# Row tile 0's attention weights first: exponentials reordered, its mask in four pieces, small sums moved

## Chip, cores and metric

One Trainium2 chip, 8 cores. Every core runs the same program on its own 256 of 2048 token rows (two row tiles of 128). The metric is the device time of the slowest core in microseconds; shown is the median of several executions.

## What is computed

The reference is a macaron layer: half a mixture-of-experts FFN, attention that keeps only large weights, half an FFN again. The attention, cut to what matters:

```python
scores = einsum('btd,bsd->bts', x, x) * scale
probs = softmax(scores, axis=-1)
vacuum_mask = probs < THRESH                       # 0.01
vac_sum = where(vacuum_mask, probs, 0.0).sum(-1, keepdims=True)
casimir = einsum('btd,od->bto', broadcast_to(vac_sum, (B, T, D)), W)
sparse_probs = where(vacuum_mask, 0.0, probs)
sparse_probs = sparse_probs / (sparse_probs.sum(-1, keepdims=True) + 1e-09)
return einsum('bts,bsd->btd', sparse_probs, x) + casimir * 0.01
```

All in float32, with D = 128, T = 1024 and x (2, 1024, 128). In the layer it is `x = x + attn(layernorm(x))`, between two `x = x + 0.5 * ffn(layernorm(x))`.

## The kernel before

A core computes the first FFN for all 1024 tokens of its batch (8 tiles of 128), then attention and the second FFN for its own two tiles only, `q` = 0 and 1. Each engine has its program written out by hand in its order; semaphores count what is done, and an engine stops at its next wait whatever stands behind it. There is no planner: the order of calls is the schedule.

The attention stage, which the change touches:

- Keys come in three parts (`PARTS`): part 0 is keys 0 to 511, part 1 is 512 to 767, part END is 768 to 1023. `normed_T` (L548) transposes the normalised tiles of a part on TensorE into PSUM, and `aT_copy` (L767) copies them to SBUF on ScalarE.
- `scores(c, q)` (L562) multiplies own tile q with part c, in `SCORE_ORDER`: (0,0), (0,1), (1,0), (END,0), (1,1), (END,1). `exp(c, q)` (L771) takes the exponential on ScalarE with the row sum as a second output (`Z_part`). Its order on ScalarE is mirrored by `EXP_ORDER` (L321), from which waits get their counts.
- On VectorE `early_sum` (L1137) and `threshold` (L1143) make 0.01 of the row sum; `keep(q, i)` (L1149) compares and multiplies one piece of the row (`PIECES`, L87: 256, 256 and 512 keys for tile 0, two of 512 for tile 1) and gives its sum. `full_sum` (L1157) makes the whole sum Z and 1/Z, `kept_sums` (L1164) the share of dropped weights and the reciprocal of the kept sum, `attention_vacuum` (L1178) adds the share times the row sums of W to X, `attention_out` (L1184) the attended rows. `att_small[q]` counts the small ones.
- TensorE transposes each kept piece (`kept_T`, L571) into the PSUM bank that `piece_ps` (L335) names, ScalarE copies it (`keptT_copy`, L776), TensorE multiplies it with the normalised rows (`attend`, L579). One 128-key step of `attend` is two instructions in the trace, one of `kept_T` is one. `keep_warm` (L590) issues products of zeros that nobody reads.
- Then `own_norm_start(q)` (L1191), POOL's `rstd` (L875) and VectorE's `normalise` give the own tile for the second FFN; `x_T` (L492) transposes it (tile 0 ahead of the last product of tile 1), VectorE copies it, `own_ups` (L416) begins.

VectorE's order in this stage before, from L1296 on:

```python
early_sum(0); threshold(0); keep(0, 0); keep(0, 1); early_sum(1)
keep(0, 2); threshold(1); full_sum(0); keep(1, 0); kept_sums(0)
attention_vacuum(0); keep(1, 1); full_sum(1); attention_out(0)
own_norm_start(0); kept_sums(1); normalise(own tile 0)
attention_vacuum(1); first_own_copy(); attention_out(1)
```

SyncE and the DMA queues have no part in this stage.

Of the kernel before, what the change touches and what calls it, by code (L numbers as in the profile page):

```python
# [11 lines left out]
P = 128  # L12
# [22 lines left out]
def build(nc, data, out):  # L35
# [50 lines left out]

    PIECES = [[(0, N // 4), (N // 4, N // 2), (N // 2, N)], [(0, N // 2), (N // 2, N)]]  # L87
    assert D == P and E == 4 and HT == 4 and NBUF == 4 and OT == 2 and NT == 8
# [6 lines left out]

    WARM_FOR_MASK, WARM_FOR_COPY = 5, 2

# [28 lines left out]
    with ExitStack() as ctx:  # L126
        def sb(name, shape, dt=F32):
            return ctx.enter_context(nc.sbuf_tensor(name, shape, dt))
# [29 lines left out]
        c_exp, c_sum, y_shift = sb("c_exp", [P, E]), sb("c_sum", [P, 1]), sb("y_shift", [P, E])  # L158
        w_sum_all = sb("w_sum_all", [P, D])
        warm = sb("warm", [P, GW], F32R)  # L160
# [8 lines left out]
        class Norm:  # L169
# [31 lines left out]
        keptT = sb("keptT", [P, OT, N])  # L201
        Z_part, kept_part = sb("Z_part", [P, OT, NPART]), sb("kept_part", [P, OT, NPART])
        Z_early, Z, Z_thresh, kept_sum, inv_Z, vac, vac_share, den, inv_den = (
            sb(n, [P, OT]) for n in ("Z_early", "Z", "Z_thresh", "kept_sum", "inv_Z", "vac", "vac_share", "den", "inv_den"))

# [114 lines left out]
        SCORE_ORDER = [(0, q) for q in range(OT)] + [(c, q) for q in range(OT) for c in range(1, NPART)]  # L320
        EXP_ORDER = [(0, 0), (0, 1), (1, 0), (END, 0), (1, 1), (END, 1)]  # L321

# [12 lines left out]
        def piece_ps(q, i):  # L335
            u = piece_count(q, i) - 1
            first, end = PIECES[q][i]
            return (h_ps[:, u, :] if u < NBUF else y_ps[:, 1, :])[:, 0:end - first]

# [46 lines left out]
        def _(pe):  # L386
# [265 lines left out]
            kept_T(0, 2)  # L652
            attend(0, 1)
            kept_T(1, 0)
            attend(0, 2)
            kept_T(1, 1)
# [29 lines left out]
        def _(act):  # L686
# [89 lines left out]
            def keptT_copy(q, i):  # L776
                act.wait_ge(keptT_ps, piece_count(q, i))
                first, end = PIECES[q][i]
                copy(keptT[:, q, first:end], piece_ps(q, i)).then_inc(keptT_done, 1)
# [45 lines left out]
            aT_copy(1)  # L825
            exp(0, 1)
            aT_copy(END)
            exp(1, 0)
            exp(END, 0)
            exp(1, 1)  # L830
            exp(END, 1)
            for q in range(OT):
                for i in range(len(PIECES[q])):
                    keptT_copy(q, i)
            load_gelu_table()
# [78 lines left out]
        def _(dve):  # L914
# [218 lines left out]
            def W_row_sum_copy():  # L1133
                dve.wait_ge(w_sum_ps, 1)
                ve.tensor_scalar(w_sum_all[:], y_ps[:, 2, 0:D], 0.01, None, ALU.mult).then_inc(w_sum_done, 1)

# [27 lines left out]
            def kept_sums(q):  # L1164

                one = slice(q, q + 1)
                dve.wait_ge(kept_done, piece_count(q, len(PIECES[q]) - 1))
                ve.tensor_reduce(kept_sum[:, one], kept_part[:, q, 0:len(PIECES[q])], AX.X, ALU.add).then_inc(att_small[q], 1)
                dve.wait_ge(att_small[q], 3)
                ve.tensor_tensor(vac[:, one], Z[:, one], kept_sum[:, one], ALU.subtract).then_inc(att_small[q], 1)  # L1170
                ve.scalar_tensor_tensor(out=den[:, one], in0=Z[:, one], scalar=SUM_EPS, in1=kept_sum[:, one],
                                        op0=ALU.mult, op1=ALU.add).then_inc(att_small[q], 1)
                dve.wait_ge(att_small[q], 4)
                ve.tensor_tensor(vac_share[:, one], vac[:, one], inv_Z[:, one], ALU.mult).then_inc(att_small[q], 1)
                dve.wait_ge(att_small[q], 5)
                ve.reciprocal(inv_den[:, one], den[:, one]).then_inc(att_small[q], 1)

            def attention_vacuum(q):  # L1178
                dve.wait_ge(w_sum_done, 1)
                dve.wait_ge(att_small[q], 6)  # L1180
                ve.scalar_tensor_tensor(out=X[:, q, :], in0=w_sum_all[:], scalar=vac_share[:, q:q + 1], in1=X[:, q, :],
                                        op0=ALU.mult, op1=ALU.add).then_inc(att_vac, 1)

            def attention_out(q):  # L1184
                dve.wait_ge(att_vac, q + 1)
                dve.wait_ge(att_small[q], 7)
                dve.wait_ge(att_ps_done, q + 1)
                ve.scalar_tensor_tensor(out=X[:, q, :], in0=att_ps(q), scalar=inv_den[:, q:q + 1], in1=X[:, q, :],
                                        op0=ALU.mult, op1=ALU.add).then_inc(att_out, 1)
# [111 lines left out]
            early_sum(1)  # L1301
            keep(0, 2)
            threshold(1)
            full_sum(0)
            keep(1, 0)
            kept_sums(0)
            attention_vacuum(0)
            keep(1, 1)
            full_sum(1)
            attention_out(0)  # L1310
            own_norm_start(0)
            kept_sums(1)
            normalise(ffn_norm, ffn_normed, OWN_PART + 1, 0, 1)
# [62 lines left out]
```

## Time and profile before

| | |
|---|---|
| median of 3 runs | 91.12 us (91.01 to 91.2) |
| profiled execution, its own time | 92.05 us |
| its span, slowest core (5) | 90.3 us |
| spans of the other cores | 88.5 to 89.3 us |
| busy: TensorE, VectorE, ScalarE | 84.5, 65.9, 58.8 us |
| attention stage, core 5 | about 61 to 73 us of the span |

The profile is one execution. Its rows give start and duration in us from the start of the span, the engine (PE is TensorE, PEld its weight loads, DVE VectorE, ACT ScalarE, POOL GpSimd), the line, the operation with its output and inputs, and in brackets how long the engine had been idle and for whom. A wait shows as that idle time; an instruction's own wait count is not printed.

### The profile page before, as it was taken

What the parts mean: (1) busy time and instruction counts of PE and PEld (TensorE: products, weight loads), DVE (VectorE), ACT (ScalarE), POOL (GpSimd) and SP (SyncE); (2) the same over time, 40 slices, a digit from 0 to 9 for tenths busy, and PEclk for the clock granted to TensorE, in tenths of its full rate; (3) what the DMA queues carried; (4) which work ended last, traced back from release to release, by engine and by line L of the source; (5) the groups of instructions that cost most, each with busy time, mean ns of one, the idle gap of its engine ahead of it and who ended that gap; (6) DMA issues with size and microseconds to landing.
All of it is one profiled execution on the core that took longest, in us unless ns stands there. A gap on an engine that the chain in (4) does not pass through costs nothing.

```text
span 90.3 us, 1511 instructions; the slowest of 8 cores (88.5 to 90.3 us)
## 1 busy us (share of the span) xinstructions
PE 84.5 (94%) x498; PEld 71.8 (80%) x498; DVE 65.9 (73%) x225; ACT 58.8 (65%) x127; POOL 20.6 (23%) x33
## 2 busy tenths in 40 slices
PE   3999769999999999999999999999999999999990
PEld 3769568866878887877888899995679979999980
DVE  2375057979999898799998978998289871894241
ACT  0733299886979769696868664846875557839210
POOL 5060054280000068583241002207000201000000
PEclk9999999999999999999999999999999999999999
DMA  0979670004720004720000000000000000000001
GB/s 10 269 182 239 193 267 37 0 1 61 305 116 4 0 0 65 305 102 0 0 0 7 0 0 0 0 0 0 0 0 11 0 0 0 0 7 0 0 0 58
DMA packets 2719, 5.05 MB, mean 56 GB/s; under 512 B 536, under 2 KB 1432, under 8 KB 2456
## 3 DMA queue, kind: packets, MB, share of 16 engines
q1 hardware_dynamic: 2136, 4.56, 17.6%
q10 hardware_dynamic: 576, 0.41, 1.5%
q8 instruction: 4, 0.07, 0.3%
q14 instruction: 3, 0.02, 0.1%
HBM read 4.80 MB, written 0.16 MB: 55 GB/s over the span
## 4 chain that ended last, share of the span: by engine, by line
PE 74%; DMA 11%; DVE 7%; ACT 3%; SPq 1%; issue 1%
DMA w_raw<-data 11%; PE h_ps L413 9%; PE h_ps L407 8%; PE h_ps L410 8%; PE y_ps L448 8%; PE y_ps L487 7%; PE y_ps L489 6%; PE y_ps L488 6%; PE y_ps L484 4%; PE h_ps L427 3%; PE y_ps L586 2%; PE h_ps L576 2%; PE prep_ps L586 2%; DVE X L1108 2%; ACT expS L773 1%; DVE aN L930 1%
## 5 line engine op out<-in xcount | busy, mean ns | idle before, releaser
L1046 DVE TENSOR_TENSOR h_lo<-h_ps,h_hi 128x512 fp32r<-128x512 f32 x24 | 16.4, 684 | 2.2 <-ACT h_ps L711 1.9
L707 ACT ACTIVATE h_hi<-h_ps,w_in_sb 128x512 fp32r<-128x512 f32 x19 | 13.1, 691 | 6.0 <-PE h_ps L413 5.6
L711 ACT ACTIVATE h_ps<-h_ps,w_in_sb 128x512 f32<-128x512 f32 x24 | 15.8, 659 | 0.8 <-PE h_ps L413 0.8
L407 PE MATMUL h_ps<-xT_hi,w_hi 128*128 128x512 f32 (+1 forms) x40 | 14.8, 371 | 0.0
L413 PE MATMUL h_ps<-xT_lo,w_hi 128*128 128x512 f32 (+1 forms) x40 | 14.3, 356 | 0.0
L711 ACT ACTIVATE h_full<-h_ps,w_in_sb 128x256 f32<-128x256 f32 x26 | 10.5, 474 | 5.4 <-PE h_ps L413 5.4
L410 PE MATMUL h_ps<-xT_hi,w_lo 128*128 128x512 f32 (+1 forms) x40 | 13.9, 348 | 0.0
L448 PE MATMUL y_ps<-w_raw,h_full 128*128 128x128 f32 x88 | 11.0, 276 | 0.0
L448 PEld LDWEIGHTS y_ps<-w_raw,h_full 128*128 128x128 f32 x88 | 10.4, 192 | 0.1
L487 PE MATMUL y_ps<-h_hi,w_lo 128*128 128x512 f32 x24 | 9.9, 412 | 0.2 <-issue 0.2
L489 PE MATMUL y_ps<-h_hi,w_hi 128*128 128x512 f32 x24 | 9.5, 395 | 0.0
L488 PE MATMUL y_ps<-h_lo,w_hi 128*128 128x512 f32 x24 | 9.5, 395 | 0.0
L413 PEld LDWEIGHTS h_ps<-xT_lo,w_hi 128*128 128x128 f32 x40 | 7.5, 188 | 1.8 <-DVE xT_lo L951 0.7
L407 PEld LDWEIGHTS h_ps<-xT_hi,w_hi 128*128 128x128 f32 x40 | 7.5, 188 | 1.6 <-ACT xT_hi L688 0.4
L410 PEld LDWEIGHTS h_ps<-xT_hi,w_lo 128*128 128x128 f32 x40 | 7.5, 188 | 1.2
L860 POOL TENSOR_TENSOR w_lo<-w_in_sb,w_hi 128x512 fp32r<-128x512 f32 x3 | 3.9, 1285 | 18.5 <-DVE y_sum L1060 12.5
L878 POOL TENSOR_TENSOR ffn_rstd<-ffn_mean_var,neg_half 128x2 f32<-128x2 f32 (+2 forms) x5 | 3.7, 734 | 15.0 <-DVE ffn_mean_var L924 15.0
L598 PE MATMUL h_ps<-warm 128*128 128x512 f32 x13 | 5.3, 577 | 1.5 <-DVE warm L1197 1.5
L1108 DVE SCALAR_TENSOR_TENSOR X<-y_ps,row_gates,X 128x128 f32<-128x128 f32 x11 | 3.4, 344 | 4.0 <-PE y_ps L448 3.8
L865 POOL TENSOR_TENSOR w_lo<-w_raw,w_hi 128x512 fp32r<-128x512 f32 x4 | 5.1, 1290 | 2.9 <-DVE ffn_normed L930 2.5
L878 POOL TENSOR_TENSOR att_rstd<-att_mean_var,neg_half 128x1 f32<-128x1 f32 (+2 forms) x4 | 2.8, 705 | 12.3 <-DVE att_mean_var L924 12.3
L487 PEld LDWEIGHTS y_ps<-h_hi,w_lo 128*128 128x128 f32 x24 | 4.5, 188 | 1.3 <-issue 0.6
(159 smaller groups left out, 166.9 us busy)
## 6 DMA issues: line engine op xcount, KB each, us to landing
gate_all<-gate_dram SPq DMA_DIRECT2D x2, 1024.0 KB, 5.2
w_raw<-data SPq DMA_DIRECT2D x4, 256.0 KB, 10.3
w_in_sb<-data SPq DMA_DIRECT2D x3, 256.0 KB, 10.5
X<-data SPq DMA_DIRECT2D x2, 128.0 KB, 3.1
X<-data SPq DMA_DIRECT2D x1, 256.0 KB, 10.0
w_in_sb<-data ACTq DMA_DIRECT2D x1, 136.0 KB, 3.6
w_in_sb<-data ACTq DMA_DIRECT2D x1, 128.0 KB, 3.1
const_in<-data ACTq DMA_DIRECT2D x1, 70.0 KB, 9.7
```

What stands on the lines that cost most here:

```text
L407: mm(ps, hi, hi_x, start=True, stop=False)
L410: mm(ps, lo, hi_x, start=False, stop=False)
L413: last = mm(ps, hi, lo_x, start=False, stop=True)
L448: last = mm(rows_ps(share, t), h_full[:, u % NBUF, i * n + t * P:i * n + (t + 1) * P], w2_raw[:, k, :], start=(k % HT == 0 and (t == 0 or ...
L487: mm(ps, w2_lo[:, k, :], hi, start=start, stop=False)
L488: mm(ps, w2_hi[:, k, :], lo, start=False, stop=False)
L489: last = mm(ps, w2_hi[:, k, :], hi, start=False, stop=stop)
L598: mm(h_ps[:, NBUF - 1, :], warm[:, 0:P], warm[:], start=True, stop=True)
L707: nc.scalar.activation(h_hi[:, b, cols], h_ps[:, b, cols], ACT.Gelu, bias=b1_col[:, k:k + 1])
L711: last = nc.scalar.activation(full[:, b, cols], h_ps[:, b, cols], ACT.Gelu, bias=b1_col[:, k:k + 1])
L878: gp.tensor_tensor(norm.rstd[:, t], norm.mean_var[:, t, 1], neg_half[:, t], ALU.pow).then_inc(norm.rstd_done, 1)
L1046: ve.tensor_tensor(h_lo[:, b, :], h_ps[:, b, :], h_hi[:, b, :], ALU.subtract).then_inc(h_lo_done, 1)
```

## The change

`PIECES` of tile 0 become four of 256 keys. ScalarE does all exponentials of tile 0, then those of tile 1, the last of which comes behind the copy of the first transposed piece. TensorE's order follows the four pieces, and 2 warm products instead of 5 stand ahead of the first. `piece_ps` puts the sixth piece into bank 0 of `y_ps`. VectorE does `full_sum(0)` ahead of `threshold(1)`, and `full_sum(1)` behind `own_norm_start(0)`. The share of dropped weights is made in one instruction, kept_sum / Z - 1, and so negative; the row sums of W are negated to match, and the counts of `att_small` fall by one.

```diff
--- before.py
+++ after.py
@@ -84,7 +84,7 @@
     X_PARTS += [(t, 1) for t in range(OT)]
     PARTS_OF_CHUNK = [2, OWN_PART, len(X_PARTS)]
 
-    PIECES = [[(0, N // 4), (N // 4, N // 2), (N // 2, N)], [(0, N // 2), (N // 2, N)]]
+    PIECES = [[(i * N // 4, (i + 1) * N // 4) for i in range(4)], [(0, N // 2), (N // 2, N)]]
     assert D == P and E == 4 and HT == 4 and NBUF == 4 and OT == 2 and NT == 8
     assert FFN1_UNITS == 32 and OWN_SHARE == 9 and LAST_SHARE % YBUF == 0
 
@@ -93,7 +93,7 @@
     ADDS_OF_FIRST = 4
 
 
-    WARM_FOR_MASK, WARM_FOR_COPY = 5, 2
+    WARM_FOR_MASK, WARM_FOR_COPY = 2, 2
 
     OWN_EARLY = 3
     OWN_AHEAD = 2
@@ -156,7 +156,7 @@
         before = sb("before", [P, E, E])
         neg_mean_rstd = sb("neg_mean_rstd", [P, OT])
         c_exp, c_sum, y_shift = sb("c_exp", [P, E]), sb("c_sum", [P, 1]), sb("y_shift", [P, E])
-        w_sum_all = sb("w_sum_all", [P, D])
+        neg_w_sum = sb("neg_w_sum", [P, D])
         warm = sb("warm", [P, GW], F32R)
         table_warm, exp_warm = sb("table_warm", [P, 1]), sb("exp_warm", [P, 1])
 
@@ -199,9 +199,9 @@
 
         expS, kept = sb("expS", [P, OT, N]), sb("kept", [P, OT, N])
         keptT = sb("keptT", [P, OT, N])
-        Z_part, kept_part = sb("Z_part", [P, OT, NPART]), sb("kept_part", [P, OT, NPART])
-        Z_early, Z, Z_thresh, kept_sum, inv_Z, vac, vac_share, den, inv_den = (
-            sb(n, [P, OT]) for n in ("Z_early", "Z", "Z_thresh", "kept_sum", "inv_Z", "vac", "vac_share", "den", "inv_den"))
+        Z_part, kept_part = sb("Z_part", [P, OT, NPART]), sb("kept_part", [P, OT, len(PIECES[0])])
+        Z_early, Z, Z_thresh, kept_sum, inv_Z, neg_vac_share, den, inv_den = (
+            sb(n, [P, OT]) for n in ("Z_early", "Z", "Z_thresh", "kept_sum", "inv_Z", "neg_vac_share", "den", "inv_den"))
 
         h_ps = ctx.enter_context(nc.psum_tensor("h_ps", [P, NBUF, GW], F32))
         y_ps = ctx.enter_context(nc.psum_tensor("y_ps", [P, YBUF, GW], F32))
@@ -318,7 +318,7 @@
             return bank[:, 0:PARTS[c][1] * P]
 
         SCORE_ORDER = [(0, q) for q in range(OT)] + [(c, q) for q in range(OT) for c in range(1, NPART)]
-        EXP_ORDER = [(0, 0), (0, 1), (1, 0), (END, 0), (1, 1), (END, 1)]
+        EXP_ORDER = [(c, q) for q in range(OT) for c in range(NPART)]
 
         def scored(c, q):
 
@@ -335,7 +335,7 @@
         def piece_ps(q, i):
             u = piece_count(q, i) - 1
             first, end = PIECES[q][i]
-            return (h_ps[:, u, :] if u < NBUF else y_ps[:, 1, :])[:, 0:end - first]
+            return (h_ps[:, u, :] if u < NBUF else y_ps[:, NBUF + 1 - u, :])[:, 0:end - first]
 
         ALL_PIECES = sum(len(p) for p in PIECES)
 
@@ -651,8 +651,10 @@
             attend(0, 0)
             kept_T(0, 2)
             attend(0, 1)
+            kept_T(0, 3)
+            attend(0, 2)
             kept_T(1, 0)
-            attend(0, 2)
+            attend(0, 3)
             kept_T(1, 1)
             attend(1, 0)
             attend(1, 1, N // 2, N - P)
@@ -823,15 +825,17 @@
             normalise_part1()
             exp(0, 0)
             aT_copy(1)
-            exp(0, 1)
             aT_copy(END)
             exp(1, 0)
             exp(END, 0)
+            exp(0, 1)
             exp(1, 1)
+            keptT_copy(0, 0)
             exp(END, 1)
-            for q in range(OT):
-                for i in range(len(PIECES[q])):
-                    keptT_copy(q, i)
+            for i in range(1, len(PIECES[0])):
+                keptT_copy(0, i)
+            for i in range(len(PIECES[1])):
+                keptT_copy(1, i)
             load_gelu_table()
             for u in range(OWN_AHEAD):
                 early_gelu(FFN1_UNITS + u, 0)
@@ -1132,7 +1136,7 @@
 
             def W_row_sum_copy():
                 dve.wait_ge(w_sum_ps, 1)
-                ve.tensor_scalar(w_sum_all[:], y_ps[:, 2, 0:D], 0.01, None, ALU.mult).then_inc(w_sum_done, 1)
+                ve.tensor_scalar(neg_w_sum[:], y_ps[:, 2, 0:D], -0.01, None, ALU.mult).then_inc(w_sum_done, 1)
 
             def early_sum(q):
 
@@ -1167,23 +1171,22 @@
                 dve.wait_ge(kept_done, piece_count(q, len(PIECES[q]) - 1))
                 ve.tensor_reduce(kept_sum[:, one], kept_part[:, q, 0:len(PIECES[q])], AX.X, ALU.add).then_inc(att_small[q], 1)
                 dve.wait_ge(att_small[q], 3)
-                ve.tensor_tensor(vac[:, one], Z[:, one], kept_sum[:, one], ALU.subtract).then_inc(att_small[q], 1)
+                ve.tensor_scalar(neg_vac_share[:, one], kept_sum[:, one], inv_Z[:, one], 1.0, ALU.mult,
+                                 ALU.subtract).then_inc(att_small[q], 1)
                 ve.scalar_tensor_tensor(out=den[:, one], in0=Z[:, one], scalar=SUM_EPS, in1=kept_sum[:, one],
                                         op0=ALU.mult, op1=ALU.add).then_inc(att_small[q], 1)
-                dve.wait_ge(att_small[q], 4)
-                ve.tensor_tensor(vac_share[:, one], vac[:, one], inv_Z[:, one], ALU.mult).then_inc(att_small[q], 1)
                 dve.wait_ge(att_small[q], 5)
                 ve.reciprocal(inv_den[:, one], den[:, one]).then_inc(att_small[q], 1)
 
             def attention_vacuum(q):
                 dve.wait_ge(w_sum_done, 1)
-                dve.wait_ge(att_small[q], 6)
-                ve.scalar_tensor_tensor(out=X[:, q, :], in0=w_sum_all[:], scalar=vac_share[:, q:q + 1], in1=X[:, q, :],
+                dve.wait_ge(att_small[q], 4)
+                ve.scalar_tensor_tensor(out=X[:, q, :], in0=neg_w_sum[:], scalar=neg_vac_share[:, q:q + 1], in1=X[:, q, :],
                                         op0=ALU.mult, op1=ALU.add).then_inc(att_vac, 1)
 
             def attention_out(q):
                 dve.wait_ge(att_vac, q + 1)
-                dve.wait_ge(att_small[q], 7)
+                dve.wait_ge(att_small[q], 6)
                 dve.wait_ge(att_ps_done, q + 1)
                 ve.scalar_tensor_tensor(out=X[:, q, :], in0=att_ps(q), scalar=inv_den[:, q:q + 1], in1=X[:, q, :],
                                         op0=ALU.mult, op1=ALU.add).then_inc(att_out, 1)
@@ -1300,15 +1303,16 @@
             keep(0, 1)
             early_sum(1)
             keep(0, 2)
+            keep(0, 3)
+            full_sum(0)
             threshold(1)
-            full_sum(0)
             keep(1, 0)
             kept_sums(0)
             attention_vacuum(0)
             keep(1, 1)
-            full_sum(1)
             attention_out(0)
             own_norm_start(0)
+            full_sum(1)
             kept_sums(1)
             normalise(ffn_norm, ffn_normed, OWN_PART + 1, 0, 1)
             attention_vacuum(1)
```

## Rows read from the trace of the kernel before

**Rows 1.** The page: span, granted clock in 40 slices, chain by engine

```profile
span 90.3 us, 1511 instructions; the slowest of 8 cores (88.5 to 90.3 us)
...
PEclk9999999999999999999999999999999999999999
...
PE 74%; DMA 11%; DVE 7%; ACT 3%; SPq 1%; issue 1%
```

**Rows 2.** The chain that ended last, attention stage: start, us, engine and line

```profile
66.07 0.59 PE y_ps L593 x5
...
69.57 0.96 PE y_ps L586 x8
70.53 0.53 PE y_ps L576 x4
71.06 1.62 PE prep_ps L586 x14
72.69 0.30 PE y_ps L500
```

**Rows 3.** Timeline, ScalarE and TensorE from the copy of part 1 on

```profile
63.22 0.39 ACT L688 ACTIVATE aT<-y_ps 128x256 f32<-128x256 f32 x1
63.25 0.38 PE L559 MATMUL y_ps<-ident,aN 128*128 128x128 f32 x2
...
63.50 0.59 ACT L773 ACTIVATE expS<-h_ps 128x512 f32<-128x512 f32 x1
...
63.66 0.70 PE L569 MATMUL h_ps<-aT 128*128 128x256 f32 x2
...
64.07 0.39 ACT L688 ACTIVATE aT<-y_ps 128x256 f32<-128x256 f32 x1
64.40 0.38 ACT L773 ACTIVATE expS<-h_ps 128x256 f32<-128x256 f32 x1
...
64.51 0.70 PE L569 MATMUL y_ps<-aT 128*128 128x256 f32 x2 [0.15 <-ACT aT L688]
...
65.25 0.38 ACT L773 ACTIVATE expS<-y_ps 128x256 f32<-128x256 f32 x1 [0.38 <-PE y_ps L569]
...
66.11 0.39 ACT L773 ACTIVATE expS<-prep_ps 128x256 f32<-128x256 f32 x1
```

**Rows 4.** Timeline, VectorE: thresholds, masks, a small sum, `attention_out(0)`

```profile
65.83 0.21 DVE L1146 TENSOR_SCALAR Z_thresh<-Z_part,Z_early 128x1 f32<-128x1 f32 x1 [0.77 <-ACT expS L773]
...
66.08 0.48 DVE L1153 SCALAR_TENSOR_TENSOR kept<-expS,Z_thresh 128x256 f32<-128x256 f32 x1
...
66.49 0.48 DVE L1153 SCALAR_TENSOR_TENSOR kept<-expS,Z_thresh 128x256 f32<-128x256 f32 x1
...
66.97 0.74 DVE L1153 SCALAR_TENSOR_TENSOR kept<-expS,Z_thresh 128x512 f32<-128x512 f32 x1
...
67.64 0.21 DVE L1146 TENSOR_SCALAR Z_thresh<-Z_part,Z_early 128x1 f32<-128x1 f32 x1
...
68.03 0.73 DVE L1153 SCALAR_TENSOR_TENSOR kept<-expS,Z_thresh 128x512 f32<-128x512 f32 x1
...
69.06 0.16 DVE L1174 TENSOR_TENSOR vac_share<-vac,inv_Z 128x1 f32<-128x1 f32 x1
...
69.60 0.75 DVE L1153 SCALAR_TENSOR_TENSOR kept<-expS,Z_thresh 128x512 f32<-128x512 f32 x1
...
70.67 0.35 DVE L1188 SCALAR_TENSOR_TENSOR X<-y_ps,inv_den,X 128x128 f32<-128x128 f32 x1
```

**Rows 5.** Timeline: copies, last product loads, `x_T`'s load, first own Gelus

```profile
67.10 0.79 ACT L688 ACTIVATE keptT<-h_ps 128x256 f32<-128x256 f32 x2 [0.52 <-PE h_ps L576]
...
70.79 1.70 PEld L586 LDWEIGHTS prep_ps<-aN,keptT 128*128 128x128 f32 x14
...
72.64 0.14 PEld L500 LDWEIGHTS y_ps<-ident,ffn_normed 128*128 128x128 f32 x1 [0.15 <-DVE ffn_normed L930]
...
74.11 1.14 ACT L724 ACTIVATE h_full<-h_ps,w_in_sb 128x128 f32<-128x128 f32 x4 [0.90 <-PE h_ps L427]
```

## The prediction

> **What bounds the kernel now.** I read the page first. Its first line gives the span (90.3 us, core 5; the other cores lie down to 88.5), and the line of the chain that ended last gives TensorE 74% of it: nearly everything is decided by what TensorE waits for and what it does [rows 1]. Then I read that chain in order of time over the attention stage: from the transposes of kept weights on it is an unbroken row of TensorE work to 72.69, where `x_T` turns the first own tile for the second FFN [rows 2]. After that TensorE is busy to the end, so what the change is worth is what it does to the start of that `x_T`. The timeline shows what the chain hides: the weight load of this `x_T` had been idle for 0.15 us, for VectorE's normalised tile [rows 5]. So two paths end there together: TensorE's 14 products of row tile 1 (loads done at 70.79 + 1.70 = 72.49), and VectorE's row from `attention_out(0)` at 70.67, which reaches `x_T` 72.64 - 70.67 = 1.97 later [rows 4, 5]. Both hang on VectorE's masks, these on ScalarE's exponentials, and these on one copy [rows 3]. A gain must pass through both paths.
>
> Below, "part 0/1/END" are the keys 0 to 511, 512 to 767, 768 to 1023; times are of core 5's span.
>
> **Step 1, exponentials reordered.** `exp(0,1)` (63.50) stood ahead of the copy of part END (64.07), though that copy's transposes were over at 63.25 + 0.38 = 63.63 and ScalarE was free of the copy before at 63.22 + 0.39 = 63.61 [rows 3]. With `exp(0,1)` moved back the copy starts at 63.67, 0.40 earlier. The scores of part END follow their copy by 0.44: 64.11, done at 64.81 (before 64.51 + 0.70 = 65.21); the scores ahead of them are done at 63.66 + 0.70 = 64.36. `exp(END,0)` starts at 64.85 and not 65.25. ScalarE is free then: `exp(1,0)` still starts at 64.40, bound by its scores, and one of 256 keys takes 0.43 from start to start (65.25 to 66.11 is two) [rows 3]. Gain **0.40**.
>
> **Step 2, row tile 0's masks.** `threshold(0)` follows at 65.43, the first mask at 65.68 [rows 4]. A 256-key mask takes 0.41 start to start (66.08 to 66.49), the 512-key one 0.67 (66.97 to 67.64), so the last piece in two costs 2 x 0.41 - 0.67 = **0.15** of VectorE. The masks start at 65.68, 66.09, then `early_sum(1)` (0.07), 66.57, 66.98, and end at 67.39. The wait of `early_sum(1)` for `exp(1,1)` holds nothing up: `exp(0,1)` starts at 65.28, `exp(1,1)` 0.57 later (63.50 to 64.07) at 65.85, its sum 0.43 on. Now `full_sum(0)` stands in front of `threshold(1)`. Before, threshold to mask took 0.39 with `full_sum(0)` between (67.64 to 68.03) and 0.25 without (65.83 to 66.08) [rows 4], and the threshold itself some 0.12; so `full_sum(0)` takes 0.27 and `threshold(1)` could go at 67.66.
>
> The Trainium skill ("VectorE: DVE Perf Modes", "The TRN2 errata") advises tiles of 512 elements or more because each SBUF instruction pays a fixed cost, and its table gives 58 cycles at 0.96 GHz, 0.06 us. By the table the split would cost 0.06 and the forecast would be 0.09 faster; the masks here show 0.15, and that is what the sum takes.
>
> **Step 3, the copy in front of `exp(END,1)`.** This is the wait that the change adds. `keptT_copy(0,0)` starts 1.02 after the first mask (66.08 to 67.10) [rows 4, 5]: 66.70. ScalarE is free from 66.28, so it stands 0.42 with `exp(END,1)` queued behind. Copy 0.40, `exp(END,1)` at 67.10 (before 66.11 [rows 3]), and the threshold is 0.58 after the start of its exponential (65.25 to 65.83): `threshold(1)` at 67.68. That ties with 67.66 of step 2, so the delayed exponential just hides behind the masks. `keep(1,0)` starts at 67.93, not 68.03: of 0.40, **0.10** is left. Queued behind `exp(END,1)` is also `keptT_copy(0,1)`: 67.53, done about 67.97, where TensorE wants it at 67.80, a stall of 0.17.
>
> **Step 4, small sums.** Between `keep(1,0)` and `keep(1,1)` lie 1.57 us [rows 4]. The negated share in one instruction drops one of four small ones (0.16 busy [rows 4]), and the vacuum update no longer waits for `inv_den`. Bounds 0 and 0.16; I take 0.09, as the dropped one partly overlapped its neighbours. `keep(1,1)` starts at 67.93 + 1.48 = 69.41, **0.19** earlier. `full_sum(1)` goes behind `own_norm_start(0)`: its two instructions then run while POOL works on the rstd, and I cost it at nothing; without that cover it would be up to 0.3 on the VectorE path.
>
> **Step 5, both paths to `x_T`.** TensorE: transposes of `kept(1,1)` and the 14 products shift by 0.19, loads done at 72.30; `x_T` no longer idles, so 72.64 becomes 72.30. VectorE: TensorE does the same 24 instructions between the first copy and the end of `attend(0,·)`, from 0.40 earlier, less the stall of 0.17; a wait for the one 512-key copy (some 0.1) goes, since the last copy of tile 0 is now 256 wide. So `attention_out(0)` is 0.23 to 0.33 earlier, and its `x_T` with it. I take **0.32** for the two: the gain is limited by whichever is later. Everything behind moves as one: ScalarE's table load starts after the last copy, 0.19 earlier, and ScalarE still waited 0.90 for the first own products before [rows 5]. No DMA is issued or passed in this stage.
>
> **Step 6, fewer warm matmuls.** The 5 in front of the masks took 0.59 in the chain [rows 2]; with 2 TensorE is done some 0.35 earlier and idles about 0.3 us until the first mask. With 5 they would have run to 66.24, just into the earlier transposes (66.2); the cut costs nothing if the clock stays up, and the page shows the granted clock at full in all slices [rows 1].
>
> **Sum.** 92.05 (span 90.3 and 1.75 around it) - 0.32 = 91.73 for the profiled execution. That one was 0.93 above the median of 91.12, by a core that came late into this stage; the stage's pattern is the same, so on the median 91.12 - 0.32 = **90.8**. Against 0.2% (0.18 us), about what a measurement of this kernel can tell from no change, that is a small but visible gain of 0.35%.
>
> **Rivals.**
> - *The lead is spent on the way (90.95 to 91.15; about no change).* `exp(END,1)` comes later than 67.10, for instance since the copy of part END or the first transposes gain less. If the 0.40 of step 1 fails wholly, `threshold(1)` is at 68.08, `keep(1,1)` at 69.81, loads done 72.70: +0.06 on `x_T`. For it: steps 2 and 3 tie within 0.02, and each later delay goes through in full. Against: the copy's inputs are ready at 63.63 by plain rows [rows 3]. Chance 0.19.
> - *More comes through (90.5 to 90.6).* If the split masks and the small sums cost less (fixed cost 0.06, dropped sum 0.16), both paths come 0.5 to 0.6 earlier. Against: the 0.41 and 0.67 are measured. Chance 0.1.
> - *TensorE's clock falls (slower).* The change takes 3 warm matmuls out and leaves short idle stretches around the first transposes. The rows show no stretch at the lower level of 1.2 GHz in the span, and before this point TensorE was busy at full clock [rows 1, 2]. If it fell, every us of TensorE work would take one more: the 14 products alone (1.62 in the chain [rows 2]) give +1.6, less the gain of 0.3: 92.4, and the whole chain from 66.2 up to 97. It decides once the stretch at 1.2 GHz holds more than 0.5 us of work. Chance 0.05. The Trainium skill ("TensorE: Matmul & The Clock Gate", "What's actually happening") says that "the default state is throttled, and activity releases the throttle", by which taking warm matmuls away is the thing to fear here.
> - A smaller loss (up to 91.4), from unpriced costs of the new order, say Exp and Copy taking turns on ScalarE: 0.06. The copies among the exponentials show none [rows 3].
>
> **Chances.** Forecast 0.60, its own range 90.6 to 90.95. Faster by over 0.2%: 0.60 + 0.10, and 0.01 of the first rival: 0.71. Within 0.2%: 0.18. Slower by over 0.2%: 0.05 + 0.06 = 0.11. The range 90.5 to 91.2 takes in both middle rivals and leaves out the clock and part of the small loss.
>
> **What would show it.** Right: `exp(END,0)` 0.4 earlier relative to the copy of part 1, `exp(END,1)` behind a copy, masks of tile 0 at 0.41, `keep(1,0)` about 0.1 and `keep(1,1)` about 0.2 earlier, no idle load in front of `x_T`, granted clock 1.0. Wrong: `threshold(1)` waiting long for ScalarE; `x_T` waiting for VectorE while TensorE had been free; transposes and products at twice their time.

## The result: 0.4% faster, and the profile after

Over 22 runs of each, the median fell from 91.16 to 90.74 us. The ratio is 0.9958 with a 95% interval of 0.9940 to 0.9976, so the gain is 0.38 us (0.0042 x 91.16), between 0.22 and 0.55. The ratio leaves out one execution of the changed kernel, of 92.66 us, in which one core ran 2 us longer than the rest. Forecast were 0.32 us less and 90.8 us.

The page of the changed kernel has TensorE at full granted clock throughout, as before [rows 1]:

```profile
span 89.5 us, 1506 instructions; the slowest of 8 cores (88.1 to 89.5 us)
...
PEclk9999999999999999999999999999999999999999
```

Its profiled core is core 3; before it was core 5. Where a core stands in time when it comes to the attention stage differs between cores and runs, so times of day can't be subtracted. I measure from one event in front of the change, the start of ScalarE's copy of key part 1: 63.22 before [rows 3], 62.80 here. All distances below are from there. On all eight cores of each of the twelve kernels profiled here they are the same within 0.02 us.

The timeline of the changed kernel, attention stage:

```profile
62.80 0.82 ACT L690 ACTIVATE aT<-y_ps 128x256 f32<-128x256 f32 x2
...
64.41 0.38 ACT L775 ACTIVATE expS<-y_ps 128x256 f32<-128x256 f32 x1
...
65.24 0.48 DVE L1157 SCALAR_TENSOR_TENSOR kept<-expS,Z_thresh 128x256 f32<-128x256 f32 x1
...
66.26 0.38 ACT L690 ACTIVATE keptT<-h_ps 128x256 f32<-128x256 f32 x1 [0.43 <-PE h_ps L576]
...
66.55 0.38 ACT L775 ACTIVATE expS<-prep_ps 128x256 f32<-128x256 f32 x1
...
67.21 0.21 DVE L1150 TENSOR_SCALAR Z_thresh<-Z_part,Z_early 128x1 f32<-128x1 f32 x1
...
67.46 0.75 DVE L1157 SCALAR_TENSOR_TENSOR kept<-expS,Z_thresh 128x512 f32<-128x512 f32 x1
...
68.99 0.75 DVE L1157 SCALAR_TENSOR_TENSOR kept<-expS,Z_thresh 128x512 f32<-128x512 f32 x1
...
69.84 0.35 DVE L1191 SCALAR_TENSOR_TENSOR X<-y_ps,inv_den,X 128x128 f32<-128x128 f32 x1
70.19 1.70 PEld L586 LDWEIGHTS prep_ps<-aN,keptT 128*128 128x128 f32 x14
...
71.46 0.33 DVE L934 TENSOR_SCALAR ffn_normed<-X,ffn_mean_var,ffn_rstd 128x128 f32<-128x128 f32 x1
...
71.84 0.14 PEld L500 LDWEIGHTS y_ps<-ident,ffn_normed 128*128 128x128 f32 x1
...
72.55 0.35 DVE L1191 SCALAR_TENSOR_TENSOR X<-prep_ps,inv_den,X 128x128 f32<-128x128 f32 x1
...
74.52 0.14 PEld L500 LDWEIGHTS y_ps<-ident,ffn_normed 128*128 128x128 f32 x1
```

The two copies of parts 1 and END now stand together (x2 in the first line); before, `exp(0,1)` stood between them. Read against [rows 3 to 5]:

| distance from the copy of key part 1, us | before | predicted | after |
|---|---|---|---|
| `exp(END,0)` | 2.03 | 1.63 | 1.61 |
| first mask | 2.86 | 2.46 | 2.44 |
| first copy of kept weights | 3.88 | 3.48 | 3.46 |
| `exp(END,1)` | 2.89 | 3.88 | 3.75 |
| `threshold(1)` | 4.42 | 4.46 | 4.41 |
| `keep(1,0)` | 4.81 | 4.71 | 4.66 |
| `keep(1,1)` | 6.38 | 6.19 | 6.19 |
| `attention_out(0)` | 7.45 | 7.12 to 7.22 | 7.04 |
| 14 product loads over | 9.27 | 9.08 | 9.09 |
| load of own tile 0's `x_T` | 9.42 | 9.08 to 9.10 | 9.04 |

The load of `x_T` has no idle time in front of it any more, and the gain at it is 9.42 - 9.04 = 0.38, the whole of the gain in time. The chain of the changed kernel, same stretch:

```profile
64.99 0.22 DVE Z_thresh L1150
...
65.24 0.90 DVE kept L1157 x4
...
66.22 0.81 DVE kept L1157 x4
...
67.21 0.22 DVE Z_thresh L1150
...
67.46 0.76 DVE kept L1157 x2
...
69.08 0.68 DVE kept L1157 x2
...
69.80 0.66 PE y_ps L576 x4
70.46 1.62 PE prep_ps L586 x14
72.08 0.12 PE y_ps L500
```

Before, this chain ran through TensorE from the last scores on [rows 2]. Now it lies on VectorE: threshold, four masks, sums, threshold, two masks, and only then TensorE. A chain that changes engine need not mean a new limit: the two paths were within 0.15 us of each other, and a small shift swaps which of them is called the chain.

Behind `x_T` a second chain matters, as the experiments show. Before, it ran `attention_out(1)` (distance 10.12), then own tile 1's transpose (12.08):

```profile
73.34 0.35 DVE L1188 SCALAR_TENSOR_TENSOR X<-prep_ps,inv_den,X 128x128 f32<-128x128 f32 x1
...
75.30 0.14 PEld L500 LDWEIGHTS y_ps<-ident,ffn_normed 128*128 128x128 f32 x1
```

After, these are at 72.55 - 62.80 = 9.75 and 74.52 - 62.80 = 11.72. From the second transpose's load to the end of the span it is 90.3 - 75.30 = 15.0 before and 89.5 - 74.52 = 15.0 after. This holds beyond the two kernels: on all eight cores of all twelve profiles, those of the experiments below among them, it is 14.9 to 15.1.

So the same distance can be taken to the end of each core (span minus start of the copy), and it separates the kernels where the clock can't:

| kernel | second transpose | end of span, eight cores |
|---|---|---|
| before | 12.08 | 27.02 to 27.08 |
| changed | 11.72 | 26.64 to 26.70 |
| exponentials alone | 11.67 | 26.59 to 26.70 |
| old order of exponentials | 12.12 | 27.00 to 27.13 |
| `full_sum(1)` early | 11.66 | 26.54 to 26.72 |
| split transposes | 12.08 | 26.98 to 27.06 |
| split transposes, sum late | 11.93 | 26.81 to 26.90 |
| `x_T` alone earlier | 12.11 | 26.98 to 27.08 |

### The profile page after: what moved, and what is told of

Its sections match the earlier page's. It is cut to its first block, busy times and chain, and to the rows that moved or that the text cites. A ratio compares the mean times of both kernels' runs of the same rounds, so it can differ in the third digit from the quotient of the medians.

```text
span 89.5 us, 1506 instructions; the slowest of 8 cores (88.1 to 89.5 us)
## 1 busy us (share of the span) xinstructions
PE 83.9 (94%) x495; PEld 71.5 (80%) x495; DVE 65.8 (74%) x225; ACT 58.6 (66%) x128; POOL 20.5 (23%) x33
## 4 chain that ended last, share of the span: by engine, by line
PE 82%; DVE 7%; DMA 6%; issue 1%; ACT 1%; SPq 0%; DVEq 0%
PE y_ps L448 11%; PE h_ps L413 10%; PE h_ps L407 10%; PE h_ps L410 10%; PE y_ps L487 7%; PE y_ps L489 6%; PE y_ps L488 6%; DMA X<-data 6%; PE y_ps L484 4%; DVE kept L1157 4%; PE h_ps L427 3%; PE h_ps L569 3%; PE prep_ps L586 2%; PE prep_ps L500 1%; ACT expS L775 1%
## 5 line engine op out<-in xcount | busy, mean ns | idle before, releaser
L598 PEld LDWEIGHTS h_ps<-warm 128*128 128x128 f32 x13 | 3.8, 306 | 2.3 <-DVE warm L1200 1.5
```

What stands on the lines that cost most here:

```text
L598: mm(h_ps[:, NBUF - 1, :], warm[:, 0:P], warm[:], start=True, stop=True)
```

## Experiments

Ten kernels ran, each in 5 rounds against the kernel before on the same chip. A ratio has an interval of 0.23 to 0.36% to either side, near the effects looked for, so the verdicts rest on distances in the profiles and the ratios only have to agree. In the expectations, Theory A is the account that this document argues for and Rival B the other one.

**The exponentials alone.** The kernel before, with this edit only:

```diff
-        EXP_ORDER = [(0, 0), (0, 1), (1, 0), (END, 0), (1, 1), (END, 1)]
+        EXP_ORDER = [(c, q) for q in range(OT) for c in range(NPART)]
...
             aT_copy(1)
-            exp(0, 1)
             aT_copy(END)
             exp(1, 0)
             exp(END, 0)
+            exp(0, 1)
             exp(1, 1)
             exp(END, 1)
```

> The kernel before with the order of exponentials alone changed (row tile 0's three in front of row tile 1's, no copy of kept weights between them). I measure the distance from the start of the copy of key part 1 to the load of x_T: 9.42 us before, 9.04 after the whole change. Theory A (the reordering makes the gain, the rest only passes it on): the first mask is 0.41 nearer, keep(1,1) is 0.4 nearer too, since the 512-key mask and full_sum stand where they stood; distance 9.02 to 9.06, time 0.4% below before, as good as the whole change. Rival B (the four pieces and the moved sums are needed for the lead to reach x_T): distance 9.25 to 9.4, time within 0.2% of before.

Measured: ratio 0.9970 (0.9941 to 0.9998). Its timeline:

```profile
62.21 0.83 ACT L688 ACTIVATE aT<-y_ps 128x256 f32<-128x256 f32 x2
...
66.21 0.21 DVE L1146 TENSOR_SCALAR Z_thresh<-Z_part,Z_early 128x1 f32<-128x1 f32 x1
...
69.25 0.35 DVE L1188 SCALAR_TENSOR_TENSOR X<-y_ps,inv_den,X 128x128 f32<-128x128 f32 x1
69.37 1.70 PEld L586 LDWEIGHTS prep_ps<-aN,keptT 128*128 128x128 f32 x14
...
71.22 0.14 PEld L500 LDWEIGHTS y_ps<-ident,ffn_normed 128*128 128x128 f32 x1 [0.15 <-DVE ffn_normed L930]
```

`threshold(1)` is at 66.21 - 62.21 = 4.00, 0.42 nearer than before; the loads of the 14 products are over at 71.07, distance 8.86, 0.41 nearer; `x_T`'s load is at 71.22 - 62.21 = 9.01. Theory A holds. Its time, 0.3% below the kernel before, agrees. This one edit does all that the whole change does, 9.01 against 9.04, and its masks lie better: `keep(1,1)` at 5.96 against 6.19. But `x_T` gets nothing from that, as it waits (0.15, as before) for own tile 0, which hangs on `attention_out(0)` at 69.25, distance 7.04, the same as in the changed kernel.

**The old order of exponentials in the changed kernel,** all else as changed:

```diff
-        EXP_ORDER = [(c, q) for q in range(OT) for c in range(NPART)]
+        EXP_ORDER = [(0, 0), (0, 1), (1, 0), (END, 0), (1, 1), (END, 1)]
...
             aT_copy(1)
+            exp(0, 1)
             aT_copy(END)
             exp(1, 0)
             exp(END, 0)
-            exp(0, 1)
             exp(1, 1)
```

> The changed kernel with the old order of exponentials, all else as changed. Theory A: the lead is gone and what the split mask and full_sum in front of threshold(1) cost is still there: first mask at its old distance, keep(1,1) 0.41 later than in the changed kernel, distance from the copy of key part 1 to x_T's load 9.40 to 9.50, time within 0.2% of the kernel before. Rival B (pieces and sums have a gain of their own): distance 9.2 to 9.3, time 0.1 to 0.25% below before.

Measured: ratio 1.0010 (0.9986 to 1.0034).

```profile
63.80 0.38 ACT L690 ACTIVATE aT<-y_ps 128x256 f32<-128x256 f32 x1
...
68.62 0.21 DVE L1150 TENSOR_SCALAR Z_thresh<-Z_part,Z_early 128x1 f32<-128x1 f32 x1
...
73.25 0.14 PEld L500 LDWEIGHTS y_ps<-ident,ffn_normed 128*128 128x128 f32 x1
```

`threshold(1)` is at 4.82 and `x_T` at 9.45, 0.41 behind the changed kernel and 0.03 behind the kernel before. The core shown (3) came to this stage 1.7 to 2.5 us later than the others; all eight have the same distances. With the run above this settles the attribution from both sides: pieces, sums and the cut warm products together have no gain of their own; without the reordering they cost 0.03.

**The last exponential in front of the first copy.**

```diff
-            keptT_copy(0, 0)
             exp(END, 1)
-            for i in range(1, len(PIECES[0])):
+            for i in range(len(PIECES[0])):
```

> The changed kernel with the last exponential in front of the first copy of kept weights. ScalarE stood 0.43 idle in front of that copy, about one exponential of 256 keys. Theory A (the exponential fits the gap): the copy starts at most 0.05 later, threshold(1) stays where VectorE's own row puts it (its exponential had 0.08 to spare), distance 9.04 to 9.09, same time as the changed kernel. Rival B (the copy in front matters): the copy and with it TensorE's products come 0.1 or more later, distance 9.15 or more.

Measured: ratio 0.9984 (0.9960 to 1.0009). The first copy is at 3.47 (3.46), `threshold(1)` at 4.42, `x_T` at 9.05. In the changed kernel ScalarE had stood 0.43 idle in front of this copy (the bracket at 66.26 above), and `exp(END,1)` fits into that. The wait that the change added cost nothing, for the reason that the prediction gave: VectorE's row of masks and sums ends no sooner. In the changed kernel `exp(END,1)` would let `threshold(1)` go at 3.75 + 0.58 = 4.33, and VectorE comes to it at 4.41.

**The threshold in front of the sums,** on top of the last edit:

```diff
             keep(0, 3)
+            threshold(1)
             full_sum(0)
-            threshold(1)
             keep(1, 0)
```

> As the run before this one (last exponential in front of the first copy), and threshold(1) in front of full_sum(0), so that the sums hide the threshold's latency again. Theory A (two paths end at x_T, and only VectorE's masks get shorter): keep(1,0) and keep(1,1) 0.13 nearer, TensorE's 14 products too, but attention_out(0) stays, bound by TensorE's products of row tile 0; distance 8.98 to 9.04, time the same as the changed kernel. Rival B (masks alone bound x_T): distance 8.91, time 0.13 us less.

Measured: ratio 0.9964 (0.9941 to 0.9987).

```profile
62.05 0.83 ACT L690 ACTIVATE aT<-y_ps 128x256 f32<-128x256 f32 x2
...
69.09 0.35 DVE L1190 SCALAR_TENSOR_TENSOR X<-y_ps,inv_den,X 128x128 f32<-128x128 f32 x1 [0.24 <-PE y_ps L586]
69.29 1.70 PEld L586 LDWEIGHTS prep_ps<-aN,keptT 128*128 128x128 f32 x14
...
71.09 0.14 PEld L500 LDWEIGHTS y_ps<-ident,ffn_normed 128*128 128x128 f32 x1
```

`keep(1,0)` and `keep(1,1)` came 0.13 and 0.14 nearer (4.53, 6.05), and the product loads are over at 70.99, distance 8.94 and not 9.09. `x_T` is at 71.09 - 62.05 = 9.04, unmoved, and `attention_out(0)` at 7.04 now shows what it waits for: 0.24 idle for TensorE's products. Theory A holds.

**No warm products.**

```diff
-    WARM_FOR_MASK, WARM_FOR_COPY = 2, 2
+    WARM_FOR_MASK, WARM_FOR_COPY = 0, 0
```

> The changed kernel with no warm products at all in the attention stage (0 and 0 for 2 and 2). TensorE then has nothing to do from the last scores to the first kept piece, about 0.8 us, and again from the second transposes to the first copy. Theory A (the clock holds, and the warm products fill idle time only): granted clock 1.0 in the stage, products at the same 0.12 each, distance from the copy of key part 1 to x_T's load 9.04, time as the changed kernel. Rival B (without them the clock falls to 1.2 GHz in this stage): products at twice their time, distance 10.5 or more, time at least 1 us above.

Measured: ratio 0.9974 (0.9951 to 0.9997). Stretches of the attention stage (start and end, length, then busy time and instructions of TensorE, its weight loads, VectorE, ScalarE and GpSimd, and the granted clock; the last two numbers are of DMA):

```profile
64.00:66.00 2.00, 1.45 (x8) 0.64 (x6) 1.61 (x10) 1.57 (x8) 0.00 (x0) 1.00 0.02 4
66.00:68.00 2.00, 1.94 (x17) 1.83 (x17) 1.89 (x12) 1.34 (x6) 0.00 (x0) 1.00 0.03 8
```

TensorE is busy for only 1.45 of the 2 us from 64 to 66, and the clock stays at 1.00, the level of 2.4 GHz, there and after. The first transposes' loads had been idle longest:

```profile
65.21 0.20 PEld L576 LDWEIGHTS h_ps<-ident,kept 128*128 128x128 f32 x2 [0.95 <-DVE kept L1157]
```

`x_T`'s load is at 9.04 and every distance is that of the changed kernel within 0.01. The slower rival of the prediction, a fall to 1.2 GHz, is refuted for this kernel even with all the warm products gone, with weight loads idle for 0.95 us. That the warm products never help, in another execution, is not shown by this.

**Reordering and short sums, three pieces.** The first experiment's kernel with the changed kernel's `kept_sums`, `attention_vacuum` and place of `full_sum(1)`:

```diff
             keep(1, 1)
-            full_sum(1)
             attention_out(0)
             own_norm_start(0)
+            full_sum(1)
             kept_sums(1)
```

> The kernel before with the exponentials reordered, plus the shorter sums and full_sum(1) behind own_norm_start(0); three pieces for row tile 0, threshold(1) in front of full_sum(0), five warm products. Theory A (attention_out(0), bound by TensorE's products of row tile 0, sets x_T): keep(1,1) another 0.05 to 0.1 nearer than with the exponentials alone (5.96 behind the copy of key part 1), the 14 product loads over at 8.76 to 8.81, but attention_out(0) still at 7.04 and x_T's load at 9.01 to 9.04; no time gained over the exponentials alone. Rival B (masks bound x_T): x_T's load at 8.9 to 8.95.

Measured: ratio 0.9977 (0.9950 to 1.0005).

```profile
62.49 0.83 ACT L688 ACTIVATE aT<-y_ps 128x256 f32<-128x256 f32 x2
...
69.52 0.35 DVE L1187 SCALAR_TENSOR_TENSOR X<-y_ps,inv_den,X 128x128 f32<-128x128 f32 x1 [0.38 <-PE y_ps L586]
...
71.53 0.14 PEld L500 LDWEIGHTS y_ps<-ident,ffn_normed 128*128 128x128 f32 x1 [0.24 <-DVE ffn_normed L930]
```

`keep(1,1)` is at 5.90, the product loads are over at 8.79, and `x_T` is still at 71.53 - 62.49 = 9.04, with 0.24 idle for own tile 0. The short sums save 0.06 on the masks (5.96 to 5.90) and nothing at `x_T`; `full_sum(1)` in its new place costs 0.03 there. Theory A holds.

**Attacking `attention_out(0)`.** Half of the transposes of tile 1's first piece go behind tile 0's last product, and `x_T` goes ahead of the last six product instructions (`kept_T` takes a range of keys for that):

```diff
-            kept_T(1, 0)
+            kept_T(1, 0, 0, N // 4)
             attend(0, 3)
+            kept_T(1, 0, N // 4, N // 2)
             kept_T(1, 1)
             attend(1, 0)
-            attend(1, 1, N // 2, N - P)
+            attend(1, 1, N // 2, N - 3 * P)
             x_T(OWN_PART)
-            attend(1, 1, N - P, N)
+            attend(1, 1, N - 3 * P, N)
```

> The kernel of the run after this one, with half of the transposes of row tile 1's first piece moved behind row tile 0's last product, and x_T four instructions earlier among the products of row tile 1. Theory A (attention_out(0) waits for TensorE's row of 24 instructions): two of them are gone from it, attention_out(0) at 6.8 instead of 7.04, and x_T's load at 8.8 if TensorE has its ten loads done by then; the copy of tile 1's first piece starts 0.4 later (about 6.9), and the products of tile 1 wait for it. First own products at 9.55 to 9.65 (9.76 in the changed kernel), time 0.1 us less at most, since attention_out(1) comes later. Rival B (attention_out(0) waits for VectorE's masks): it stays at 7.04 and all of this loses 0.2 us.

Measured: ratio 1.0017 (0.9989 to 1.0045). Both theories missed: `attention_out(0)` came neither at 6.8 nor at 7.04 but at 7.01, `x_T` at 8.98, the first own products at 9.70, all a little sooner than in the changed kernel, and yet the kernel lost all of the gain. `attention_out(1)` was at 10.11 and the second transpose at 12.08, where the kernel before had them (10.12, 12.08).

The next kernel was the base of this one, the changed kernel with all three small reorderings (`exp(END,1)` in front of the copies, `threshold(1)` in front of `full_sum(0)`, `full_sum(1)` in front of `attention_out(0)`); against the fourth experiment:

```diff
             keep(1, 1)
+            full_sum(1)
             attention_out(0)
             own_norm_start(0)
-            full_sum(1)
             kept_sums(1)
```

> The changed kernel with the last exponential in front of the copies, threshold(1) in front of full_sum(0), and full_sum(1) back in front of attention_out(0). Theory A: in the changed kernel the six small sums of row tile 1 run past POOL's rstd by some 0.05 and delay the normalisation of own tile 0; with two of them back in the wait for TensorE's products they do not, and attention_out(0) stays at 7.04: x_T's load at 9.01, 0.03 nearer than in the changed kernel, no difference in time that can be measured. Rival B (full_sum(1) in front delays attention_out(0)): it moves from 7.04 to 7.1 or later, x_T's load to 9.1.

Measured: ratio 0.9967 (0.9941 to 0.9993); `attention_out(0)` 7.04, `x_T` 9.00, second transpose 11.66. Theory A holds. It is the best by distances together with the exponentials alone, by 0.04 at `x_T`, too little for the clock to tell.

Two kernels then took the miss apart. The first is the split one with `full_sum(1)` behind `own_norm_start(0)` again:

```diff
             keep(1, 1)
-            full_sum(1)
             attention_out(0)
             own_norm_start(0)
+            full_sum(1)
             kept_sums(1)
```

> The run with the split transposes, with full_sum(1) behind own_norm_start(0) again. There attention_out(0) had come at 7.01 though row tile 0's last products were 0.21 nearer. Theory A (it waits for the later of two: TensorE's products of tile 0 and, there, VectorE's row of keep(1,1) and full_sum(1), which ends at 7.0): with the sum out of the way attention_out(0) comes at 6.8 and x_T's load at 8.8, both 0.2 nearer. Rival B (something else holds attention_out(0) at 7.0, a fixed lag behind the copies or the masks): it stays. In either case attention_out(1), 10.1 in that run, stays within 0.1 of it, since the products of tile 1 still wait for the late copy, and by the theory that attention_out(1) sets the end, the time stays about 0.4 us above the changed kernel.

Measured: ratio 0.9992 (0.9957 to 1.0028).

```profile
62.23 0.83 ACT L694 ACTIVATE aT<-y_ps 128x256 f32<-128x256 f32 x2
...
69.05 0.35 DVE L1194 SCALAR_TENSOR_TENSOR X<-y_ps,inv_den,X 128x128 f32<-128x128 f32 x1
...
69.82 1.19 PEld L589 LDWEIGHTS prep_ps<-aN,keptT 128*128 128x128 f32 x10 [0.32 <-ACT keptT L694]
...
72.19 0.35 DVE L1194 SCALAR_TENSOR_TENSOR X<-prep_ps,inv_den,X 128x128 f32<-128x128 f32 x1 [0.48 <-PE prep_ps L589]
...
74.16 0.14 PEld L500 LDWEIGHTS y_ps<-ident,ffn_normed 128*128 128x128 f32 x1 [0.36 <-DVE ffn_normed L937]
```

`attention_out(0)` is at 69.05 - 62.23 = 6.82 and `x_T` at 8.82. So `attention_out(0)` waits for the later of two things: TensorE's products of tile 0, and VectorE's row to the end of `keep(1,1)` and whatever follows it. In the first split kernel the second had hidden the first. But `attention_out(1)` is at 72.19 - 62.23 = 9.96, and the second transpose at 11.93, 0.21 behind the changed kernel, although `x_T` is 0.22 ahead of it. (`attention_out(1)` was expected to stay within 0.1 of 10.11; it came 0.15 sooner. And the time, expected some 0.4 us above the changed kernel, is 0.2 above it by the distance to the end of the cores.)

The expectation laid the late `attention_out(1)` to the late copy of tile 1's first piece, for which the first product load stood 0.32 idle. The rows don't bear that out: the ten loads are over at 69.82 + 1.19 = 71.01, distance 8.78, and `x_T` starts at 8.82. What sets `attention_out(1)` is the six product instructions behind `x_T`: it follows `x_T`'s load by 1.13 in the first split kernel (10.11 - 8.98) and 1.14 here, against 0.71 in the changed kernel (9.75 - 9.04), where two stand there.

The second is the kernel with `full_sum(1)` early, with `x_T` alone moved ahead of the last six product instructions:

```diff
-            attend(1, 1, N // 2, N - P)
+            attend(1, 1, N // 2, N - 3 * P)
             x_T(OWN_PART)
-            attend(1, 1, N - P, N)
+            attend(1, 1, N - 3 * P, N)
```

> The kernel with full_sum(1) in front of attention_out(0), with x_T alone moved four instructions earlier among the products of tile 1; masks, transposes and copies untouched. Theory A (behind x_T a second chain, attention_out(1) to the second own tile's transpose, sets the end, and it needs all products of tile 1): x_T's load stays at 9.0, since own tile 0 is not ready sooner, TensorE stands idle about 0.5 in front of it, four products slip behind it; attention_out(1) at 10.05 to 10.15 instead of 9.7, the second transpose at 12.0 to 12.1 instead of 11.66, first own products at 9.7 as before, time 0.35 to 0.45 us more. Rival B (the first own products set the end): time unchanged within 0.1 us.

Measured: ratio 1.0001 (0.9968 to 1.0034).

```profile
62.93 0.82 ACT L690 ACTIVATE aT<-y_ps 128x256 f32<-128x256 f32 x2
...
71.93 0.14 PEld L500 LDWEIGHTS y_ps<-ident,ffn_normed 128*128 128x128 f32 x1 [0.52 <-DVE ffn_normed L933]
...
73.07 0.35 DVE L1190 SCALAR_TENSOR_TENSOR X<-prep_ps,inv_den,X 128x128 f32<-128x128 f32 x1 [0.48 <-PE prep_ps L586]
...
75.04 0.14 PEld L500 LDWEIGHTS y_ps<-ident,ffn_normed 128*128 128x128 f32 x1 [0.36 <-DVE ffn_normed L933]
```

`x_T`'s load is at 9.00 as in its base, with 0.52 idle in front of it; `attention_out(1)` waits 0.48 for the products that slipped behind, at 73.07 - 62.93 = 10.14; it follows `x_T`'s load by 1.14 again, with no transposes split and no copy late. The second transpose is at 12.11 and the end of the cores at 26.98 to 27.08, where the kernel before has it: the whole gain is gone. The ratio agrees, though its interval alone would not tell this kernel from its base. From the second transpose's load to the end of the span (90.0 on this core) it is again 15.0. Theory A holds: the second own tile carries the end, and `x_T` mattered as the thing behind which its last products and VectorE's copy stand.

## Why the prediction was right

- *Bound.* Two paths ending together at `x_T` was right, and the runs show both: in the changed kernel they tie within 0.05. That what the change is worth is what it does to the start of `x_T` was wrong: the end of the kernel hangs on the next chain, `attention_out(1)` to the second transpose. In this change the two moved together (0.38 and 0.36), as the same two product instructions stand behind `x_T` in both kernels, so the number did not suffer. As the prediction does not look at that chain, this part is luck; with `x_T` moved alone they part, and the same reasoning would have missed by 0.4 us.
- *Step 1.* 0.40 predicted, 0.42 measured at `exp(END,0)`.
- *Step 2.* The four masks ran at 0.40 to 0.41 each. The fixed cost of a split is 0.81 - 0.67 = 0.14 (3.33 to the sums at 4.14, against 3.75 to 4.42 before), where 0.15 was taken. The 58 cycles of the Trainium skill's table ("VectorE: DVE Perf Modes", "The TRN2 errata") would have given an estimate of 0.06, with which the trace does not agree. The prediction passed over what the same section says below that table: the row under-predicts the duration of a single instruction, whose measured fixed term is some 150 cycles, an estimate of 0.16 us at 0.96 GHz. The 0.14 measured here, start to start, lies near that, and the trace agrees with the advice that each piece pays anew.
- *Step 3.* The new wait was forecast rightly as just hidden, with 0.08 to spare. Its two sizes were misread from the rows. The 0.43 from one exponential to the next is not ScalarE's pace but TensorE's: the scores end at 65.05 + 0.59 = 65.64 and 65.48 + 0.59 = 66.07, each 0.04 ahead of its exponential.

```profile
65.05 0.59 PE L569 MATMUL h_ps<-aT 128*128 128x256 f32 x2
...
65.48 0.59 PE L569 MATMUL prep_ps<-aT 128*128 128x256 f32 x2
...
65.68 0.38 ACT L773 ACTIVATE expS<-h_ps 128x256 f32<-128x256 f32 x1
```

  The 0.40 between two copies is in the same way the pace of the masks (0.41) and their transposes. With its inputs long there, `exp(END,1)` starts 0.29 behind the copy (66.26 to 66.55) and the next copy 0.35 behind it (66.90), where 0.40 and 0.43 were taken. So `keptT_copy(0,1)` was at 4.10 and not 4.31, the stall of 0.17 never came, and the products after it followed the transposes without a gap.
- *Step 4.* Mis-sized: the short sums save 1.57 - 1.53 = 0.04 between the masks of tile 1 and not 0.09. The threshold came 0.05 sooner than predicted, and by luck the two misses cancel in `keep(1,1)`. `full_sum(1)` was costed at nothing and costs 0.03: with it VectorE's small sums end after POOL's rstd, and `x_T`'s load follows `attention_out(0)` by 2.00 and not 1.97.
- *Step 5.* TensorE path: loads over at 9.08 predicted, 9.09 measured. VectorE path: 0.23 to 0.33 predicted, 0.41 measured at `attention_out(0)`, the missing stall again; less the 0.03 of step 4 that is the 0.38, where 0.32 was taken. The prediction let TensorE allow no more than 0.34, with `x_T` starting where the row of the last product load ends; the load of `x_T` started 0.05 ahead of that end (71.84 against 70.19 + 1.70 = 71.89). With the product loads over 0.15 sooner (fourth experiment) it stood at the same 9.04, so VectorE's path sets it.
- *Step 6.* Right: with 2 warm products, and with none, the granted clock stayed at 1.00.
- *Rivals.* The slower one was tested and fell. The first, the lead spent on the way, did not happen, but its price was near: with the old order of exponentials `x_T` came 0.03 behind the kernel before, where +0.06 was worked out. More did not come through: of its two conditions, a split at 0.06 and a dropped sum at 0.16, neither held (0.14 and 0.04). Nor did the smaller loss: Exp and Copy taking turns on ScalarE cost nothing, 0.29 and 0.35 from start to start.

What the prediction left unsaid is that of the change's parts only one was needed. Its own sum pointed there: 0.40 came from step 1, and steps 2 and 3 took 0.30 of that away from the masks again. What it did not ask is whether the split was needed for the rest. The first experiment shows that it was not, and also that masks nearer by 0.42 instead of 0.19 bring nothing more, as `x_T` then waits for `attention_out(0)`.

## What to carry to other kernels

In a pipeline of two tiles, put the first tile's inputs in front of the second's on the engine that feeds both, and look for an instruction whose inputs have long been there while a longer one of the other tile stands ahead: one exponential in front of one copy was worth 0.4 us here. Make such a move alone first, since splitting pieces and rearranging sums around it added nothing. Before pulling a consumer forward, list what then slips behind it: `x_T` four instructions sooner cost 0.4 us through the second tile. To see how much slips, count the instructions on each side: here two product instructions behind `x_T` became six, and what needs them all came 0.4 us later. And compare kernels by distances from an event ahead of the change: they were good to 0.02 us, where 11 to 13 timed executions gave 0.23 to 0.36% (0.2 to 0.3 us) to either side.

## What the hardware showed beyond that

- On ScalarE, with the inputs long there, an exponential of 256 keys with its row sum started 0.29 us after a copy of that size (changed kernel), and 0.35 after another such exponential (exponentials alone, 64.77 to 65.12; the scores of the second were over at 64.05 + 0.59 = 64.64):

```profile
64.77 0.39 ACT L773 ACTIVATE expS<-h_ps 128x256 f32<-128x256 f32 x1
...
65.12 0.39 ACT L773 ACTIVATE expS<-prep_ps 128x256 f32<-128x256 f32 x1
```

- TensorE's granted clock stayed at 1.00 from 62 to 72 us with no warm product in the stage, its weight loads idle for 0.95 us once and for 0.30 us a little later.
